# A new order for the instructions of all engines around the first attention heads of a two-layer gated model

**Trace summary.** One profiled execution on the slowest core, in us unless ns is written; L12 is line 12 of the kernel. 1 busy time (PEld: TensorE's weight loads), 2 busy tenths in 40 slices (PEclk: granted clock), 3 DMA queues, 4 the chain that ended last, 5 costly groups with the idle time before them and its releaser, 6 DMA issues.

```text
span 670.5 us, 9544 instructions
## 1 busy us (share of the span) xinstructions
PE 571.7 (85%) x2690; PEld 429.6 (64%) x2690; DVE 486.4 (73%) x1078; ACT 358.0 (53%) x799; POOL 425.1 (63%) x416
## 2 busy tenths in 40 slices
PE   5779778866695788999998979989999998889993
PEld 3444434533353577777777868878887886669982
DVE  4688889979897478786898867987667753534435
ACT  2987876676262483447743458534554457224430
POOL 1087879677394876667766957768876857404440
PEclk9988899987798798999999989999999999989997
DMA  8796011000001000000000000042000220035124
GB/s 293 280 355 206 0 63 57 7 0 1 0 0 32 0 1 0 1 1 1 0 1 9 25 1 1 1 168 74 9 1 1 86 57 1 32 99 148 64 78 166
DMA packets 12922, 38.93 MB, mean 58 GB/s; under 512 B 2720, under 2 KB 9248, under 8 KB 11016
## 3 DMA queue, kind: packets, MB, share of 16 engines
q1 hardware_dynamic: 11000, 33.21, 14.7%
q0 software_dynamic: 1872, 5.12, 2.2%
HBM read 32.15 MB, written 15.51 MB: 71 GB/s over the span
## 4 chain that ended last, share of the span: by engine, by line
PE 39%; DVE 16%; issue 6%; POOL 4%; ACT 3%; SPq 1%; DMA 1%; DVEq 0%; POOLq 0%; ACTq 0%
PE ps L489 9%; PE ps L707 6%; PE ps L732 5%; PE ps L743 4%; DVE hs L1489 3%; PE ps L865 3%; PE ps L719 2%; PE ps L779 2%; PE ps L695 2%; DVE rr L1461 2%; DVE x L1660 1%; DVE stage L1481 1%; ACT work L1092 1%; PE ps L821 1%; DVE stage L1483 1%
## 5 line engine op out<-in xcount | busy, mean ns | idle before, releaser
L1092 ACT ACTIVATE work<-ps,hs,rq 128x256 f32<-128x256 f32 x128 | 71.1, 560 | 112.4 <-DVE hs L1494 112.3
L1707 POOL TENSOR_TENSOR work<-work,bcz 128x512 f32<-128x512 f32 x64 | 81.9, 1288 | 21.7 <-DVE work L1320 21.6
L562 PE MATMUL ps<-work,nwin 128*128 128x512 f32 x128 | 72.7, 652 | 13.2 <-DVE stage L1326 7.1
L1752 POOL TENSOR_TENSOR work<-work 128x512 f32<-128x512 f32 x60 | 62.4, 1040 | 28.4 <-ACT work L1085 27.9
L1489 DVE TENSOR_REDUCE hs<-ps 128x2 f32<-128x512 f32 x64 | 44.0, 688 | 43.4 <-PE ps L707 43.3
L1772 POOL TENSOR_TENSOR work<-work,hs 128x512 f32<-128x512 f32 x64 | 66.7, 1042 | 11.8 <-DVE hs L1499 11.8
L743 PE MATMUL ps<-G,work 128*128 128x256 f32 x256 | 67.3, 386 | 4.1 <-DVE work L1505 4.0
L1085 ACT COPY work<-ps 128x512 f32<-128x512 f32 x64 | 37.7, 589 | 57.1 <-PE ps L489 57.0
L732 PE MATMUL ps<-work,ctxn 128*128 128x256 f32 x256 | 67.6, 387 | 0.0
L707 PE MATMUL ps<-stage 128*128 128x256 f32 x256 | 66.5, 383 | 0.4 <-DVE work L1320 0.4
L489 PE MATMUL ps<-rA,xT 128*128 128x512 f32 x192 | 57.5, 437 | 7.1 <-DVE x L1419 3.2
(11 more groups left out here) (271 smaller groups left out, 1391.8 us busy)
## 6 DMA issues: line engine op xcount, KB each, us to landing
slots<-in_fill SPq DMA_DIRECT2D x8, 1028.0 KB, 18.9
eraw<-in_gu SPq DMA_DIRECT2D x1, 2816.0 KB
stage<-in_w SPq DMA_DIRECT2D x2, 1024.0 KB, 10.0
G<-in_Wo SPq DMA_DIRECT2D x1, 2048.0 KB, 13.0
eraw<-by_slot SPq DMA_DIRECT2D x2, 1024.0 KB, 6.0
G<-slots SPq DMA_DIRECT2D x13, 128.5 KB, 2.6
work<-slots SPq DMA_DIRECT2D x10, 128.5 KB, 2.1
sraw<-in_sh SPq DMA_DIRECT2D x1, 1088.0 KB
```

The costliest lines, as they stand in the source:

```text
L562: pe.matmul(ps[:, Y_BANK, :], nwin[:, P - CH - CH * jj:2 * P - CH - CH * jj], hC[n % HC], start=(jj == 0), stop=(jj == JT - 1)).then_inc(s ...
L1092: act.activation(Pb[n % 4][:, qt, :], ps[:, n % 2, qt * S:qt * S + S], ACT.Exp, bias=hs[:, n % 4, 2 + qt:3 + qt], scale=rq[:, (n // GRP) % ...
L1707: pool.tensor_tensor(hC[n % HC], hb[n % HB], Cs[hf], ALU.mult).then_inc(s["hc_done"], 1)
L1752: pool.tensor_tensor(psq[p % 2], praw[p % 4], praw[p % 4], ALU.mult).then_inc(s["psq_done"], 1)
```

**Starting point.**

| quantity | before |
|---|---|
| time, median of 3 (lowest to highest) | 671.13 us (669.17 to 672.82) |
| the profiled execution's own time | 672.38 us |
| its span | 670.5 us |
| PE busy | 571.7 us, 85% of the span |
| PE weight loads busy | 429.6 us, 64% |
| DVE busy | 486.4 us, 73% |
| ACT busy | 358.0 us, 53% |
| POOL busy | 425.1 us, 63% |
| mean granted clock of PE | 0.951 |

**Task.**

```python
def reference(x, ctx_1024, ...):
    # x: (4, 256, 256); ctx_1024: (4, 256, 128)
    x = x + tanh(g_xattn[0]) * _L0_xattn_ref(ctx_1024, _layernorm(x), ...)   # the scan
    x = x + tanh(g_ffn[0]) * _L0_ffn_ref(_layernorm(x), w1, w2)             # bitlinear, gelu twice, bitlinear
    x = x + tanh(g_xattn[1]) * _L1_xattn_ref(_layernorm(x), ctx_1024, ...)   # 16 heads a batch
    x = x + tanh(g_ffn[1]) * _L1_ffn_ref(_layernorm(x), ...)                # 8 experts, 2 of them for a token
    return x

def _L1_xattn_ref(hidden_states, encoder_hidden_states, Wq, Wk, Wv, Wo, gq, gk):
    q = rmsnorm((hidden_states @ Wq).reshape(B, Sq, H, D), gq)
    k = rmsnorm((encoder_hidden_states @ Wk).reshape(B, Skv, H, D), gk)
    v = (encoder_hidden_states @ Wv).reshape(B, Skv, H, D)
    attn = softmax(einsum('bqhd,bkhd->bhqk', q, k) * scale)
    out = einsum('bhqk,bkhd->bqhd', attn, v).reshape(B, Sq, H * D)
    return out @ Wo
```

**Change tried.** Only the order of each engine's list changes; no instruction is added or removed. The function `first_heads(us)` places a step at so many us behind the scan's end, since 0.2 head periods stand for 1 us there. On every engine the steps of heads 0 to 4 and of pieces 4 to 11 are placed one by one (before, only scores 0 and 1 and pieces 4 to 7 were). The feed-forward of batch 1 moves: on DVE f_stat 0.65, f_norm about two and f_quant 2.4 head periods later, its transposes and products (f_xqT to f_down) 2.25 later for the first tile and 1.31 later for the second, whose distance to the first shrinks from 1.94 to 1 head period. The layer norm of batch 1 that follows (a_stat, a_xn, a_lnT) moves 0.87 to 1.37 later. The same kind of replacement in ACT's list is left out below.

```diff
"f_stat": 2.29, "f_norm": 2.79, "f_quant": 3.26, "f_xqT": 4.35, "f_up": 5.35, "f_square": 6.13, "f_peak": 7.14, "f_scale": 7.8, "f_scale2": 8.55, "f_round": 9.19,
...
-    "f_stat1": 5.9, "f_norm1": 6.15, "f_quant1": 6.5, "a_stat1": 15.48, "a_xn1": 16,
+    "f_stat1": 6.55, "f_norm1": 8.25, "f_quant1": 8.9, "a_stat1": 16.85, "a_xn1": 17.05, "a_lnT1": 17.4,
     "m_stat": 10.53, "m_xn": 11.7, "m_T": 11.91, "m_route": 12.73, "m_pick": 13.31, "m_mask": 14.3, "m_rank": 15.5, "m_pos": 16.2,
...
     return 6.1 + (pos - 64) * 0.36
+def first_heads(us):
+
+    return 64 + us / 1.8
+
+
 FIRST_ORDER = {
...
-           ("scores", 0, 63.5), ("piece", 4, 64.75), ("scores", 1, 65), ("yT", 2, 65.6), ("yT", 3, 65.7), ("piece", 5, 66.0), ("piece_T", 4, 67.3),
-           ("piece", 6, 67.2), ("piece_T", 5, 68.6), ("piece", 7, 68.4)],
+           ("scores", 0, first_heads(0.2)), ("piece", 4, first_heads(4.3)), ("scores", 1, first_heads(5.8)), ("yT", 2, first_heads(6.8)), ("yT", 3, first_heads(7.2)), ("piece", 5, first_heads(7.8)), ("probs_T", 0, first_heads(9.3)), ("piece", 6, first_heads(10)), ("scores", 2, first_heads(12.0)), ("values", 0, first_heads(12.9)), ("piece_T", 4, first_heads(13.0)), ("probs_T", 1, first_heads(13.3)), ("piece", 7, first_heads(13.8)), ("project_out", 0, first_heads(15.4)), ("scores", 3, first_heads(15.9)), ("piece_T", 5, first_heads(16.3)), ("values", 1, first_heads(16.7)), ("probs_T", 2, first_heads(17.5)), ("project_out", 1, first_heads(18.2)), ("piece", 8, first_heads(18.6)), ("piece_T", 6, first_heads(19.4)), ("piece", 9, first_heads(21.0)), ("piece_T", 7, first_heads(21.3)), ("values", 2, first_heads(21.6)), ("piece", 10, first_heads(24.0)), ("piece_T", 8, first_heads(23.2)), ("piece", 11, first_heads(26.5)), ("scores", 4, first_heads(22.4))],
...
             *[("hi", 4 + i, 7.6 + .8 * i) for i in range(4)], ("B", 1, 12.4), ("C", 1, 12.5),
...
             ("piece_T", 0, 47.1), ("f_hT", 0, 48.1), ("f_peak", 1, 47.4), ("f_scale", 1, 48.5), ("f_scale2", 1, 48.6), ("f_down", 0, 49.3),
...
-            ("piece", 3, 58.6), ("piece_T", 3, 59.4), ("head_max", 0, 64.56), ("scores", 0, 65.45), ("head_max", 1, 65.83), ("piece", 4, 65.95), ("piece", 5, 67.2),
-            ("piece_T", 4, 67.6), ("piece", 6, 68.5), ("piece_T", 5, 68.9), ("piece", 7, 69.6),
-            ("y_out", 3, 65.3), ("y_gate", 3, 65.4), ("x1", 2, 65.8), ("x1", 3, 65.85)],
+            ("piece", 3, 58.6), ("piece_T", 3, 59.4), ("head_max", 0, first_heads(1.5)), ("scores", 0, first_heads(4.6)), ("y_out", 3, first_heads(4.8)), ("y_gate", 3, first_heads(5.6)), ("head_max", 1, first_heads(6.8)), ("x1", 2, first_heads(7.6)), ("piece", 4, first_heads(8.5)), ("x1", 3, first_heads(9.3)), ("scores", 1, first_heads(10.0)), ("f_norm", 1, first_heads(10.4)), ("piece", 5, first_heads(12.4)), ("head_max", 2, first_heads(13.2)), ("values", 0, first_heads(13.6)), ("piece_T", 4, first_heads(13.8)), ("project_out", 0, first_heads(16.0)), ("piece", 6, first_heads(14.6)), ("scores", 2, first_heads(15.2)), ("head_max", 3, first_heads(16.9)), ("piece_T", 5, first_heads(17.1)), ("values", 1, first_heads(17.7)), ("piece", 7, first_heads(17.9)), ("project_out", 1, first_heads(18.6)), ("scores", 3, first_heads(18.9)), ("piece_T", 6, first_heads(20.1)), ("piece", 8, first_heads(21.6)), ("piece_T", 7, first_heads(21.9)), ("values", 2, first_heads(22.3)), ("piece", 9, first_heads(24.2)), ("piece_T", 8, first_heads(24.0)), ("piece", 10, first_heads(27.0)), ("piece", 11, first_heads(29.5)), ("head_max", 4, first_heads(23.3)), ("scores", 4, first_heads(25.2))],
...
              ("f_stat", 0, 37.2), ("f_norm", 0, 38.6), ("piece", 0, 39.3), ("piece", 1, 40.7), ("piece_pow", 0, 42.7), ("piece_pow", 1, 43.7),
...
-             ("piece", 3, 58.2), ("piece_pow", 3, 59.3), ("scores", 0, 65.4), ("piece", 4, 65.5), ("piece_pow", 4, 66.2),
-             ("piece", 5, 66.8), ("piece_pow", 5, 67.4), ("piece", 6, 68.2), ("piece_pow", 6, 68.8), ("piece", 7, 69.0), ("piece_pow", 7, 69.9),
+             ("piece", 3, 58.2), ("piece_pow", 3, 59.3), ("f_stat", 1, first_heads(4.2)), ("scores", 0, first_heads(4.9)), ("piece", 4, first_heads(6.5)), ("piece_pow", 4, first_heads(9.3)), ("scores", 1, first_heads(10.2)), ("f_norm", 1, first_heads(10.8)), ("piece", 5, first_heads(11.3)), ("piece_pow", 5, first_heads(13.2)), ("piece", 6, first_heads(12.9)), ("scores", 2, first_heads(15.4)), ("piece_pow", 6, first_heads(15.5)), ("piece", 7, first_heads(16.3)), ("piece_pow", 7, first_heads(18.8)), ("scores", 3, first_heads(19.2)), ("piece", 8, first_heads(20.3)), ("piece_pow", 8, first_heads(22.5)), ("piece", 9, first_heads(22.9)), ("piece_pow", 9, first_heads(25.2)), ("piece", 10, first_heads(25.9)), ("piece_pow", 10, first_heads(28)), ("piece", 11, first_heads(28.3)), ("piece_pow", 11, first_heads(30.5)), ("scores", 4, first_heads(25.5)),
              *[("wq_lo", k, 70.2 + 2.78 * (k - 4)) for k in range(4, 8)]],
 }
...
     for b in range(1, B):
-        t, lag = (3, AT["second"] - 1) if b == 1 else (16 * (b - 1), AT["second"])
+        t, lag = (5.25, 1) if b == 1 else (16 * (b - 1), AT["second"])
         for name in ("f_stat", "f_norm", "f_quant"):
             yield AT[name + "1"] if b == 1 else t + AT[name], name, b
         yield t + AT["f_xqT"], "f_xqT", b
             for name in ("f_up", "f_square", "f_peak", "f_scale", "f_scale2", "f_round", "f_hT", "f_down"):
                 yield t + AT[name] + lag * a, name, 2 * b + a
         for name in ("a_stat", "a_xn", "a_lnT"):
-            yield 16 * (b - 1) + AT[name + "1" if b == 1 and name != "a_lnT" else name], name, b
+            yield 16 * (b - 1) + AT[name + "1" if b == 1 else name], name, b
     routing = ("stat", "xn", "T", "route", "pick", "mask", "rank", "pos", "weight")
     for b in range(B - 1):
         for name in routing:
```

More of the change, by code:

```diff
@@ L138 @@
             ("f_up", 0, 42.3), ("f_square", 0, 43.4), ("f_up", 1, 45.3), ("f_square", 1, 46.4),
-            ("c_lnT", 0, 53.1), ("piece", 2, 54.6), ("c_lnT", 1, 56.1), ("piece", 3, 57.6), ("scores", 0, 65.1), ("piece", 4, 65.2), ("scores", 1, 66.4), ("piece", 5, 66.5), ("piece", 6, 67.6),
-            ("piece", 7, 68.9), ("f_xqT", 0, 40.8), ("f_hT", 0, 48.1), ("f_hT", 1, 51.2),
+            ("c_lnT", 0, 53.1), ("piece", 2, 54.6), ("c_lnT", 1, 56.1), ("piece", 3, 57.6), ("scores", 0, first_heads(2.7)), ("piece", 4, first_heads(6)), ("scores", 1, first_heads(8)), ("piece", 5, first_heads(9.4)), ("probs_T", 0, first_heads(10)), ("scores", 2, first_heads(12.8)), ("piece", 6, first_heads(12.5)), ("probs_T", 1, first_heads(14)), ("piece", 7, first_heads(15.6)), ("scores", 3, first_heads(17.2)), ("probs_T", 2, first_heads(18.2)), ("piece", 8, first_heads(19.9)), ("piece", 9, first_heads(22.4)), ("piece", 10, first_heads(25.4)), ("piece", 11, first_heads(27.9)), ("scores", 4, first_heads(23.9)),
+            ("f_xqT", 0, 40.8), ("f_hT", 0, 48.1), ("f_hT", 1, 51.2),
             ("piece_T", 0, 47.1), ("piece_T", 1, 49.9), ("piece_T", 2, 58.1), ("piece_T", 3, 59.4),
```

**After the run.** The kernel now needs 0.86% more time.

The changed kernel takes 675.84 us (median of 4, 674.86 to 679.42) against 670.15 us of the kernel before (median of 4, with one more execution than in the table above): 1.0086 times as long, 95% interval 1.0055 to 1.0117. It is slower, by just under one per cent. The profiled execution has a span of 673.9 us.

A forecast was written before the change was run, and what follows sets the result against it. It took a chain of waits between DVE, POOL and ACT as the bound behind the scan's end, PE and DVE not full. About 9 us, less 3, plus 5, less 1.5 gave about 9.5 us: 661.5 us, between 652 and 668.

The forecast's parts named there:

- y_out: At the scan's end: y_out and its transposes, put ahead of batch 1's f_norm on DVE, give about 3.5 us.
- the first heads had slack and a low clock: In the three stretches shown, PE idles 8.8 us of 30; clock 0.59 to 0.83 makes some 5 us more slow matmuls.
- Its clock of 0.59 for pieces 5 to 7: Before the change, pieces 5 to 7 run before head 2 at a granted PE clock of 0.59.
- the cost of the feed-forward's later place: Heads 5 to 11: batch 1's feed-forward, packed closer, loads DVE and costs about 1.5 us.
- displaced work of PE: First heads: some 3 us of PE work (a piece, the first up product), done by then before, now comes later.
- the later heads as full for PE: After the first heads: the later heads fill PE, so the gain of about 9.5 us is kept to the end.
- Scores 4: First heads: scores 4 comes 27 us behind scores 0 (35.7 before, 22.4 in the new list), about 9 us earlier.
- The gain around 250 us: Stretch around 250 us, where PE idles 2.46 us at clock 0.83: about 5 us gained.
- The other side: Slower case: compressed feed-forward makes batch 1's queries late, PE waits about 12 us for its layer norm ahead of piece 18: 674 us.
- The chance of 0.08: Whole kernel: the chance given to slower, beside 0.83 for faster and 0.09 for same.

**Why the prediction was wrong.**

**The main cause.** The change moved the rounding of both tiles of batch 1's first-layer feed-forward, and the second product of the first tile, out of heads 4 to 8, where PE had 4.1 us of gaps, into heads 8 to 12, where the rest of it and the layer norm behind it already were and PE was busy 20.33 of 21.37 us. Those heads now take 30.38 us, 9.0 more, and the interleaving of the first heads gives back only part of it. With the feed-forward's move alone on the old order, the same heads take 30.38 us too and the kernel 1.0126 times the time before; with the new first heads but the feed-forward back at about its old times they take 21.01 us. That run is no faster in all, 1.0087, as its first heads take 5.8 us more than before. By the trace the sum, from the scan's end to head 63, is: 1.6 us gained by head 0, 1.8 by head 4, 0.6 lost by head 8, 9.0 lost by head 12, about 1 us regained after it: 5.2 us later. The measured medians differ by 5.7 us (675.84 against 670.15). That the two agree so well is partly luck: the spans of the two traces differ by 3.4 us, as the scan ended 1.6 us earlier in the changed kernel's.

**The steps that held.** The forecast read rightly that y_out, the output of the scan's last quarter, stood behind the quantisation on DVE, and that the new order lets it and its transposes go ahead: from the scan's end y_out came 3.3 us earlier and the transposes 2.7, where 3.5 were put in. It read rightly that the first heads had slack and a low clock: the granted clock of heads 0 to 4 rose from 0.74 to 0.89. (Its clock of 0.59 for pieces 5 to 7 is that of 210 to 220 us; pieces 6 and 7 ran behind that, at 0.72 in 220 to 230.)

**The step that failed most: the cost of the feed-forward's later place.** It was put at 1.5 us of DVE load, beside 3 us of displaced work of PE. Heads 8 to 12 became 9.0 us longer. The forecast took the later heads as full for PE, so that a gain would last, and did not draw the other half of that: what is put into a full stage lengthens it, by the work and by the waits of an in-order list. In that window PE idles 4.5 us more, first 2.6 us for a rounding on DVE and then 2.0 us behind the layer norm, and its granted clock falls from 1.00 to 0.89. Of the 9.0 us, 4.5 are that idle time and by an estimate 1.8 are work that was moved in and 2.7 are matmuls at a lower clock.

**The first heads.** Scores 4, the scores of head 4, was forecast at 27 us behind scores 0 and came at 31.4 (35.7 before): 4.3 us of gain where 9 were put in, and 3.2 from the scan's end. The forecast knew that f_norm and f_quant, the normalisation and quantisation of batch 1's feed-forward, stay among these heads, but counted only DVE's gaps and not who waits behind them: POOL stood still 3.7 us for a reciprocal of head 2 that came behind f_quant on DVE. With f_quant placed 3.4 us later scores 4 stayed where it was, since PE's list then waited 4.5 us for f_quant's result. With f_norm and f_quant placed later still, heads 0 to 4 took 32.9 us, and f_quant again stood in the chain ahead of scores 4. What these heads take without it was not measured.

**The gain around 250 us.** About 5 us were expected from the stretch around 250 us, since PE idled there at a low clock. Heads 4 to 8 took 27.04 us, and 26.48 before: nothing was gained. The gelus of both tiles now fall there; before, one of them did. The timeline of the changed kernel shows their price on ACT:

```profile
236.14 1.28 ACT L1043 ACT_TABLE_LOAD   x1 [3.92 <-PE ps L623]
237.43 1.26 ACT L1043 ACTIVATE bcz<-ps,q 128x512 f32<-128x512 f32 x2
238.73 1.06 ACT L1048 ACTIVATE bcz<-bcz 128x1024 f32<-128x1024 f32 x1
239.80 1.28 ACT L1093 ACT_TABLE_LOAD   x1
```

Each gelu costs two table loads of 1.28 us, one there and one back to the exponential, and ACT is busy 20.85 us in this window against 14.80. PE waited 2.4 us for it at 238.84.

**The other side.** The forecast named a late layer norm of batch 1, with PE waiting 12 us, as the way to the slower side, at 674 us. The side and the size were near, the mechanism was not: the transposes of the layer norm came 8.8 us later from the scan's end than before, but PE idled only 0.3 us ahead of them. PE's extra idle time in heads 8 to 12 is 4.5 us, mostly a wait of 2.6 us for the rounding and one of 2.0 for a copy of values that stood behind the layer norm on DVE. That 674 us came near the measured time is luck. The chance of 0.08 was too low, since the assumption that a moved chain is absorbed was never set against the room in the windows that took it.

**What stays open.** No half of the change was faster alone: the feed-forward's move measured 1.0126 and the new first heads with the feed-forward at about its old times 1.0087. In the latter run heads 0 to 4 took 39.06 us, with two waits of 4.8 us each for f_quant and the gelu. An order of both that interleaves without those waits was not tried. What packing the two tiles closer costs by itself is open too: with their old distance back, and the first tile earlier for it, heads 8 to 12 took 27.07 us, heads 0 to 4 3.9 us more than in the changed kernel, and the kernel 1.0103 times the time before.

**What to carry to other kernels.**

Work that is moved out of a stage with gaps can save little there and cost in full, and more, where it lands (here heads 4 to 8, which it left, became 0.6 us longer, and heads 8 to 12, which took it, 9.0), so read the window that receives it, busy time of each engine against its length, before the one that it leaves. In static in-order lists a moved chain also brings its waits: each of its steps can hold every later step of the engine. A gain in a latency-bound stage counts only if the same window has not lost work to a later one that is full.

**What the runs showed of the hardware.**

Two DVE operations of the layer norm of batch 1, 0.73 us together before, took 2.17 us in the changed kernel, while POOL ran two operations beside them. The timeline before, and after:

```profile
277.72 0.73 DVE L1445 TENSOR_SCALAR work<-x,mv,rstd 128x256 f32<-128x256 f32 x2
277.78 1.01 POOL L1763 TENSOR_TENSOR rq<-rr,nhalf 128x4 f32<-128x4 f32 x1
```

```profile
283.58 1.04 POOL L1753 TENSOR_TENSOR work<-work 128x512 f32<-128x512 f32 x1
283.64 2.17 DVE L1446 TENSOR_SCALAR work<-x,mv,rstd 128x256 f32<-128x256 f32 x2 [0.81 <-POOL rstd L1741]
284.58 1.09 POOL L1773 TENSOR_TENSOR work<-work,hs 128x512 f32<-128x512 f32 x1
```

The first DVE operation began 0.06 us behind POOL's square of 128x512, and the pair ended 0.14 us behind the end of POOL's second. Before, POOL ran a power of 128x4 beside it and the pair was not slowed. The Trainium skill, page "SBUF — State Buffer", section "Who interferes with whom", says that a tensor_scalar in a two-port mode and a GpSimd operation exclude each other for a whole instruction: the one that issues first has the shared ports, and the other waits. The trace agrees for POOL's large operations, 2.17 us against 0.73; that these two ran in a two-port mode is not shown by it. In the changed kernel these 1.4 us delayed the copy for which PE waited 2.0 us; with the feed-forward's move alone the pair took 2.17 us too, and with the feed-forward back at about its old times 0.73.
